# Five small reorderings in a one-core cross-attention, recurrence and feed-forward kernel

**Trace summary.** One profiled execution on the slowest core, in us unless ns is written; L12 is line 12 of the kernel. 1 busy time (PEld: TensorE's weight loads), 2 busy tenths in 40 slices (PEclk: granted clock), 3 DMA queues, 4 the chain that ended last, 5 costly groups with the idle time before them and its releaser, 6 DMA issues. The chain is left out here.

```text
span 666.8 us, 12973 instructions
## 1 busy us (share of the span) xinstructions
PE 650.5 (98%) x5696; PEld 344.6 (52%) x5696; DVE 320.4 (48%) x666; ACT 96.5 (14%) x164; POOL 78.4 (12%) x93
## 2 busy tenths in 40 slices
PE   9999999999999999999998999999999999999996
PEld 4488888874555545554555433433442443354442
DVE  2797458741865587557656611021111111111897
ACT  2312001212321000000002111011101110200221
POOL 1020010000003330233033000000000000030222
PEclk9999999999999999999999999999999999999999
DMA  8960000025149431031129999999999999999823
GB/s 340 417 236 1 3 2 1 1 97 252 46 148 401 198 125 31 34 127 63 32 101 364 365 393 422 414 358 370 382 403 375 401 402 345 420 383 413 347 112 126
DMA packets 28856, 157.57 MB, mean 236 GB/s; under 512 B 3744, under 2 KB 4992, under 8 KB 15488
## 3 DMA queue, kind: packets, MB, share of 16 engines
q1 hardware_dynamic: 24624, 147.73, 56.4%
q10 hardware_dynamic: 4176, 9.01, 3.6%
HBM read 144.67 MB, written 12.06 MB: 235 GB/s over the span
## 5 line engine op out<-in xcount | busy, mean ns | idle before, releaser
L1712 PE MATMUL ps<-mem 128*32 128x512 f32 x1024 | 131.2, 593 | 0.8 <-ACT mem L594 0.8
L1597 PE MATMUL ps<-mem 128*128 128x512 f32 x256 | 114.5, 594 | 0.0
L1420 PE MATMUL ps<-mem 128*128 128x256 f32 x448 | 100.2, 382 | 0.0
L594 ACT ACTIVATE mem<-ps 128x512 f32<-128x512 f32 (+1 forms) x83 | 45.6, 560 | 369.2 <-PE ps L1378 230.0
L1420 PEld LDWEIGHTS ps<-mem 128*128 128x128 f32 x448 | 84.1, 190 | 12.4 <-issue 1.0
L1392 PE MATMUL ps<-mem 128*128 128x512 f32 x192 | 86.8, 600 | 0.0
L1597 PEld LDWEIGHTS ps<-mem 128*128 128x128 f32 x256 | 47.1, 190 | 52.4 <-issue 52.1
L1257 DVE TENSOR_TENSOR mem<-ps,mem 128x512 f32<-128x512 f32 x16 | 11.1, 691 | 126.3 <-PE ps L1712 126.2
L1832 PE MATMUL ps<-mem 128*32 128x256 f32 x1024 | 65.4, 380 | 3.2 <-DMA mem<-in_L_ffn_d_w_dram 3.0
L1820 PE MATMUL ps<-mem 128*32 128x512 f32 x512 | 64.0, 594 | 0.7 <-DMA mem<-in_L_ffn_d_w_dram 0.7
L515 POOL TENSOR_TENSOR mem<-mem 128x1 f32<-128x1 f32 (+3 forms) x26 | 18.9, 726 | 385.1 <-DVE mem L1230 184.0
(11 more groups left out here) (163 smaller groups left out, 525.2 us busy)
## 6 DMA issues: line engine op xcount, KB each, us to landing
mem<-in_L_ffn_d_w_dram SPq DMA_DIRECT2D x85, 1024.0 KB, 8.3
mem<-in_x_dram SPq DMA_DIRECT2D x2, 2048.0 KB, 18.9
mem<-in_xT_dram SPq DMA_DIRECT2D x2, 2048.0 KB, 25.1
mem<-in_WqT_dram SPq DMA_DIRECT2D x4, 1024.0 KB, 23.9
mem<-in_WoT_dram SPq DMA_DIRECT2D x1, 4096.0 KB, 12.5
mem<-in_x_dram SPq DMA_DIRECT2D x8, 512.0 KB, 3.5
mem<-in_L_ffn_agg_w_dram SPq DMA_DIRECT2D x4, 1024.0 KB, 7.6
mem<-in_L_ffn_gate_w_dram SPq DMA_DIRECT2D x1, 4096.0 KB, 18.8
```

Of the source, the lines that this page charges most:

```text
L594: return nc.scalar.activation(dst, src, ACT.Copy)
L1420: last = nc.tensor.matmul(to, w[:, k, :], xs[:, k, :], start=k == 0, stop=k == QUAD - 1)
L1597: last = nc.tensor.matmul(bank(2 + n), oT[:, g, k, :], woT[:, k, n * BANK:(n + 1) * BANK], start=(k == 0), stop=(k == KD - 1))
L1712: last = nc.tensor.matmul(bank(4 + n)[r, :], zT[:, k, r], gw[:, k, n * BANK:(n + 1) * BANK], start=(k == 0), stop=(k == KD - 1))
```

**Starting point.**

- time, median of 3 runs: 664.57 us (663.95 to 664.83)
- profiled execution, its own time: 668.57 us
- its span: 666.8 us
- PE busy: 650.5 us (98%)
- VectorE busy: 320.4 us (48%)
- ScalarE busy: 96.5 us (14%)
- GpSimd busy: 78.4 us (12%)
- mean granted TensorE clock: 0.999 of full speed

**Reference program.**

```python
x = x + xattn(layernorm(x), ctx)                    # 16 heads, causal, Wq, Wkv_expand, Wout
x = x + ssm(layernorm(x), ...)                      # h = A*h + gamma*B u (complex, 128 states), y = Re(C h) + D*u
x = x + ffn(layernorm(x), ...)

def ffn(x):
    x_norm = layer_norm(x, in_gamma, in_beta)
    thought = x_norm[:, -1, :] @ agg_w + agg_b      # the last token of each sequence alone
    for _ in range(4):
        t = gelu(layer_norm(thought, pn_gamma, pn_beta) @ d1_w + d1_b)   # 1024 -> 4096
        thought = thought + (t @ d2_w + d2_b)                            # 4096 -> 1024
    broadcast = (thought @ bc_w + bc_b)[:, None, :]
    gate = sigmoid(x @ gate_w + gate_b)
    out = x + gate * broadcast
    return layer_norm(out, out_gamma, out_beta)
```

**Patch.** Five moves; no arithmetic is added or taken away.

- `last_weights` runs right behind `powers`, ahead of the attention of the second half of the tiles, into columns that `tT` takes over later.
- `gates` waits for bank A's copy ahead of a tile's first product and for bank B's copy ahead of the fifth (KD // 2 is 4).
- `minus_mean` of the last tile stands behind its `summed`, ahead of the finishing of tile 5 and the centring of tile 6.
- The last tile is stored in two halves, each behind its own half of `finish`.
- The first spreading product needs two of the four quarters of `bcast`, and waits for these two.

```diff
--- before.py
+++ after.py
@@ -146,7 +146,6 @@
         gate_bias = take(D, R_T)
         last_product = shaped(take(BANK, R_T + D), w=2, m=2 * BT, t=SQ)
         th_old = take(W4, R_T + D + BANK)
-        last_weight = shaped(take(2 * SQ, R_T + D + BANK + W4), w=2, t=SQ)
         h_last = shaped(take(2 * NB, R_T + D + BANK + W4 + 2 * SQ), c=2, b=NB)
         last_sum = shaped(take(4 * BT, R_T + D + BANK + W4 + 2 * SQ + 2 * NB), w=2, c=2, b=BT)
         row_pick = take(2 * NB - BT, R_T + D + BANK + W4 + 2 * SQ + 2 * NB + 4 * BT)
@@ -177,6 +176,7 @@
         mvz = shaped(take(2 * G), g=G, c=2)
         zscale = take(G)
         zshift = take(G)
+        last_weight = shaped(take(2 * SQ, top[0]), w=2, t=SQ)
         tT = shaped(take(2 * P), c=2, m=P)
 
         ring = [take(SLOT, R_T + (1 + i) * SLOT) for i in range(3)] + [take(SLOT, R_WKV + SLOT)]
@@ -477,10 +477,14 @@
             sp.wait_ge(bc_full, 1)
             for t in range(4, G):
                 bring_back(t)
-            for t in range(G):
+            for t in range(G - 1):
                 sp.wait_ge(fin_ready, 2 * t + 2)
                 sp.dma_start(out_t[t, :, :], x_back[:, t, :]).then_inc(out_done, 16)
-            sp.wait_ge(out_done, 16 * G)
+            for n in range(2):
+                h = slice(n * BANK, (n + 1) * BANK)
+                sp.wait_ge(fin_ready, 2 * (G - 1) + n + 1)
+                sp.dma_start(out_t[G - 1, :, h], x_back[:, G - 1, h]).then_inc(out_done, 16)
+            sp.wait_ge(out_done, 16 * (G + 1))
 
 
         @block.gpsimd
@@ -845,6 +849,19 @@
                     then(ts(apow[:, l, 1:2], col[13], 2.0, None, ALU.mult))
                     then(ts(apow[:, l, 2:3], col[13], -2.0, None, ALU.mult))
 
+            def last_weights():
+
+                nc.vector.memset(last_weight[:, 0, SQ - 1:SQ], 1.0)
+                then(nc.vector.memset(last_weight[:, 1, SQ - 1:SQ], 0.0))
+                for l in range(5):
+                    s = 2 ** l
+                    near, far = slice(SQ - s, SQ), slice(SQ - 2 * s, SQ - s)
+                    a, b, nb = (apow[:, l, i:i + 1] for i in range(3))
+                    re, im = last_weight[:, 0], last_weight[:, 1]
+                    then(ts(last_weight[:, :, far], last_weight[:, :, near], a, None, ALU.mult))
+                    chain.one(stt(re[:, far], im[:, near], nb, re[:, far], ALU.mult, ALU.add))
+                    then(stt(im[:, far], re[:, near], b, im[:, far], ALU.mult, ALU.add))
+
             def tile_stats(t):
                 if t % TG == 0:
                     dve.wait_ge(xs_in[t // TG], 16)
@@ -1077,6 +1094,7 @@
             quarter21(7)
             quarter12(7)
             powers()
+            last_weights()
 
             def residual(g, n):
 
@@ -1117,19 +1135,6 @@
                 dve.wait_ge(bu_evac, g + 2)
                 for l in range(5):
                     level(l)
-
-            def last_weights():
-
-                nc.vector.memset(last_weight[:, 0, SQ - 1:SQ], 1.0)
-                then(nc.vector.memset(last_weight[:, 1, SQ - 1:SQ], 0.0))
-                for l in range(5):
-                    s = 2 ** l
-                    near, far = slice(SQ - s, SQ), slice(SQ - 2 * s, SQ - s)
-                    a, b, nb = (apow[:, l, i:i + 1] for i in range(3))
-                    re, im = last_weight[:, 0], last_weight[:, 1]
-                    then(ts(last_weight[:, :, far], last_weight[:, :, near], a, None, ALU.mult))
-                    chain.one(stt(re[:, far], im[:, near], nb, re[:, far], ALU.mult, ALU.add))
-                    then(stt(im[:, far], re[:, near], b, im[:, far], ALU.mult, ALU.add))
 
             def last_state():
 
@@ -1204,8 +1209,6 @@
                 residual(g, 1)
                 if g < G - 1:
                     add_states(g - 1, g == 1)
-                if g == 2:
-                    last_weights()
                 if g == OLD:
                     z_variances(0, OLD)
             z_shifts(0, OLD, 1)
@@ -1304,7 +1307,8 @@
             for j in range(NJ):
                 r = slice(32 * j, 32 * j + 32)
                 last = tt(bcast[r, j, :], bank(6)[r, 0:W4], packed["bc_b"][r, :], ALU.add)
-            last.then_inc(bc_ready, 1)
+                if j % 2:
+                    last.then_inc(bc_ready, 1)
             gate_sum(G - 1, 1)
 
             def gated(t, n):
@@ -1354,11 +1358,12 @@
             for t in range(G):
                 if t + 1 < G:
                     gated(t + 1, 0)
-                minus_mean(t)
-                if t + 1 < G:
+                if t < G - 1:
+                    minus_mean(t)
                     gated(t + 1, 1)
-                if t + 1 < G:
                     summed(t + 1)
+                if t == G - 2:
+                    minus_mean(G - 1)
                 if t:
                     finish(t - 1)
                 centred(t)
@@ -1704,6 +1709,7 @@
                     gate_next[0] += 1
                     if u == 0:
                         pe.wait_ge(a_free, turned[t][0])
+                    if u == KD // 2:
                         pe.wait_ge(b_free, turned[t][1])
                     if k == 0:
                         pe.wait_ge(g_read, 2 * t + n + 1)
@@ -1849,10 +1855,11 @@
             gates(2)
 
 
-            pe.wait_ge(bc_ready, 1)
             pe.wait_ge(b_free, B.n)
             def broadcast(t):
                 for n in range(2):
+                    if t == 0:
+                        pe.wait_ge(bc_ready, n + 1)
                     if t >= 2:
                         pe.wait_ge(bb_read, 2 * t - 3 + n)
                     nc.tensor.matmul(bank(2 + 2 * (t % 2) + n), spread[:, t, :],
```

**Estimate beforehand.** TensorE was taken to bound the kernel up to the tail, there VectorE and finally the last store. 1.4 + 0.5 + 0.1 + 0.45 + 0.4 = 2.85 us gave 661.7, with a little eaten 661.9 us, range 660.9 to 663.5.

**After the run.** Change in run time: -0.44%.

With the change the kernel takes 662.93 us (median of 22 runs, 660.34 to 666.4); the kernel before, run beside it, took 665.73 us (22 runs). The ratio is 0.9956, 95% interval [0.9945, 0.9968]: 0.44% faster, about 2.9 us. The profiled execution took 663.85 us, its span is 662.1 us.

A forecast was written before the change was run, and what follows sets the result against it.

The forecast's parts named there:

- the term of the mean: Tail: an earlier mean lets the last tile's variance run beside the previous tile's finishing, removing VectorE's wait for GpSimd; 0.45 us.
- the weights: Attention, near 253 us: moving the last tokens' weights behind the powers removes TensorE's idle time for bank B's copy; 1.4 us.
- the store: End of the kernel: half the last store starts about 0.7 us earlier, of which perhaps 0.4 us is gained.
- the spreading: Tail: splitting the first spreading product gives at most 0.1 us, since gate products hold TensorE until nearly the same moment.
- The gates: At 362.10 us: the first four gate products needn't wait for ScalarE's second copy; about 0.5 us.
- The rival: Feed-forward stage: shifted weight loads meet TensorE worse, first two terms lost, 3.0 us of waits doubled; 666.6 us; slower 0.04.
- a little be eaten: Feed-forward stage: nearly tight weight loads take a little of the weights' and gates' gains, moving the forecast from 661.7 to 661.9 us.

**Why the prediction was right in its sum and wrong in some of its terms.**

The prediction gave 661.9 us, 2.7 us under the 664.57 then known, with 660.9 to 663.5 as its range; measured were 662.93 us, 2.8 us under the 665.73 of the runs beside it. The absolute time came out 1.0 us higher because the kernel before, known from three runs, took 1.2 us more in 22. That the two differences agree to 0.1 us is in part luck: the term of the mean was 0.34 us too large, those of the weights, the store and the spreading together 0.56 too small, and 0.36 us of TensorE's time ahead of 243 us went that no term had.

**The main cause is the order of VectorE's work ahead of a copy that TensorE waits for.** In the kernel before, the last tokens' weights stood ahead of the copy of bank B of tile 2, and TensorE waited for that copy. The prediction said that the wait goes whole when the weights go to idle time of VectorE. With that move alone the kernel took 663.55 us against 665.74 (0.38% less, interval 0.25% to 0.51%). With the weights merely put behind that copy instead of ahead of it, it took 663.74 us against 666.47 (0.42% less, 0.21% to 0.63%). So what paid was the order, and not the idle time at 150 us, where they went. The order cost that much because the weights were long in that place: 5.5 us, of which a GpSimd instruction beside them made up 2.1 (below); at 3.4 us, without that instruction, TensorE didn't wait.

**The term of the weights was too small: 1.4 us.** It was the idle time in the row of the waiting products, which is counted from the modelled end of the last one. From start to start of the output products around it the stretch fell from 13.00 to 11.32 us: 1.68 us. The rest is overlap that the row doesn't show: the 32 products with B take 3.73 us when they run on, and 1.05 and 2.94 us as groups of 8 and 24 around the wait, 0.26 us more. TensorE's shorter wait of 0.27 us at 203 us went as well, in both kernels that have the weights at 150 us (0.36 and 0.37 us from start to start), and stayed in the other six profiled ones.

**The prediction took the weights' length as given; it was not theirs.** The kernel before shows why they took 5.5 us (timeline):

```profile
247.25 2.35 POOL L545 TENSOR_TENSOR mem<-mem 128x1024 f32<-128x1024 f32 x1
247.26 2.36 DVE L1130 TENSOR_SCALAR mem<-mem 128x2 f32<-128x2 f32 x1
...
250.04 0.23 DVE L1130 TENSOR_SCALAR mem<-mem 128x4 f32<-128x4 f32 x1
```

An operation on two elements per partition took 2.36 us beside a GpSimd instruction of 2.35, and its neighbour on four took 0.23. With another form of VectorE's operation nothing changed (2.36 us again, 666.06 us against 665.74). With GpSimd's instruction taken away, which leaves out one addition of that tile, it took 0.23 us, the weights 3.4, and TensorE's wait was gone with the weights in their old place (663.98 us against 666.47). At 150 us no GpSimd instruction ran beside them, and there they took 3.4 us too.

The Trainium skill, "SBUF — State Buffer", section "Who interferes with whom", says that VectorE and GpSimd share a pair of ports, which an instruction holds to its end: VectorE contends for it in its two-port modes (copies and tensor_scalar can enter them) and, against a GpSimd instruction that reads SBUF but not against one that only writes, when it has two SBUF inputs. The trace agrees as far as GpSimd's TENSOR_TENSOR goes, which reads SBUF: the form with one tensor input and that with two were held for the same 2.36 us, to its end. That the form with one input ran in a two-port mode is inferred from this. What a GpSimd instruction that only writes does to the form with two inputs, no run here shows.

**The term of the mean was too large: 0.45 us predicted, 0.11 measured.** The prediction took VectorE's idle time ahead of the last finishing step, 0.46 us, as the gain, because the last tile's variance, made by ScalarE from the mean, would run beside the finishing of tile 6. It did so before already (659.27 us, beside the step that starts at 659.26); the earlier mean puts it beside the finishing of tile 5. The timeline of the kernel before (sum, finish of tile 5, centring and finish of tile 6):

```profile
655.37 1.29 DVE L1324 SCALAR_TENSOR_TENSOR mem<-mem 128x1024 f32<-128x1024 f32 x1
...
656.58 1.40 DVE L1347 SCALAR_TENSOR_TENSOR mem<-mem,ps 128x512 f32<-128x512 f32 x2
...
657.89 1.28 DVE L1338 SCALAR_TENSOR_TENSOR mem<-mem 128x1024 f32<-128x1024 f32 x1
...
659.26 1.41 DVE L1347 SCALAR_TENSOR_TENSOR mem<-mem,ps 128x512 f32<-128x512 f32 x2
```

And of the kernel after (sum, mean, finish of tile 5, centring and finish of tile 6):

```profile
651.36 1.28 DVE L1328 SCALAR_TENSOR_TENSOR mem<-mem 128x1024 f32<-128x1024 f32 x1
652.57 0.08 DVE L1328 DVE_READ_ACCUMULATOR mem<-mem 128x1 f32 x1
652.69 0.15 DVE L1336 TENSOR_SCALAR mem<-mem 128x1 f32<-128x1 f32 x1
652.81 1.41 DVE L1351 SCALAR_TENSOR_TENSOR mem<-mem,ps 128x512 f32<-128x512 f32 x2
654.13 1.28 DVE L1342 SCALAR_TENSOR_TENSOR mem<-mem 128x1024 f32<-128x1024 f32 x1
655.50 1.41 DVE L1351 SCALAR_TENSOR_TENSOR mem<-mem,ps 128x512 f32<-128x512 f32 x2
```

The mean now stands right behind the sum that it reads, and from the start of the sum to that of the next finish VectorE takes 1.45 us, where it took 1.21. In its old place, between a centring and the finish that waits for it, the mean cost nothing: from that centring to that finish are 1.37 us with the mean between them (657.89 to 659.26 before) and without it (654.13 to 655.50). The wait of 0.46 us is gone and the last step shortens by 0.36 us (from the finish of tile 6 to that of tile 7, 3.06 us before and 2.70 after), but 0.24 us are given back ahead of it.

**The store and the spreading were a little too small:** 0.4 us predicted and 0.58 measured from the last finish to the end; 0.1 predicted and 0.20 measured ahead of the first spreading product. With the three changes of the tail alone (mean, store, spreading) all three steps came out the same in the trace (0.6 us for the store, 0.1 for the mean, 0.2 for the spreading), and the time was 665.16 us against 665.74 (ratio 0.9983, 0.9960 to 1.0006), which can't be told from no change.

**The gates:** 0.5 us predicted for waiting for one copy instead of two, 0.54 measured at that place; alone it changed the time by nothing that could be told (665.95 us against 665.74; ratio 1.0000, 0.9984 to 1.0016), so whether these 0.5 us reach the end is not shown.

**The rival, that loads of weights bound the feed-forward stage and eat what is gained ahead of it,** is refuted for the weights by the kernel with them alone: it was 2.2 us faster, and its waits for loads were 2.0 us. The prediction read 3.0 us of such waits in the kernel before and left out a second row of 0.7; in the kernel after they were 4.3 us, not twice 3.7, and the stage took 0.11 us longer. The prediction let a little be eaten, 0.2 us. That can't be judged: in the eight profiles this stage took between 239.2 and 242.7 us, with 1.2 to 4.3 us of waits for loads, and no order with the changes.

What stays open: the three kernels that lose the wait for the copy (weights at 150 us, weights behind the copy, GpSimd's instruction taken away) were 0.38%, 0.42% and 0.54% faster, where 1.68 us are 0.25%, and 0.31% with the 0.37 us ahead of 243 us that the first also lost. For the last of them, where GpSimd also has less to do, the interval (0.32% to 0.76%) leaves 0.25% out, and no row shows where the rest comes from.

**What to carry to other kernels.**

When the busiest engine waits for a copy, look at what stands ahead of that copy in the other engine's order: putting work that nobody needs yet behind the copy was worth as much here, within the intervals, as finding idle time for it. Compare the duration of each small instruction there with what the same instruction takes elsewhere: it may be held. Size a wait from start to start of the instructions around it. Before counting an idle gap at the end as gain, ask what the moved instruction hid behind in its old place: a small one between two dependent steps may have been free, and directly behind its own input it isn't.

**What the runs showed of the hardware that was not expected.**

A VectorE instruction of 0.23 us took 2.36 us beside a GpSimd TENSOR_TENSOR, in two forms, with neither row marked as waiting: the time stands in its duration, not as idle time, so a list of waits doesn't show it. Statistics of a tile beside GpSimd's other TENSOR_TENSOR were not held: two in 1.29 us.

The same hold stands once more in both kernels, ahead of another copy of bank B. In the kernel after, a TENSOR_SCALAR that takes 0.17 us at its other place (two elements instead of six) takes 2.35 beside GpSimd, and TensorE then idles 0.48 us for the copy; none of the five moves touches this place, and no run took the hold away there (timeline):

```profile
350.10 2.35 POOL L547 TENSOR_TENSOR mem<-mem 128x1024 f32<-128x1024 f32 x1 [0.93 <-DVE mem L810]
350.13 2.35 DVE L1183 TENSOR_SCALAR mem<-mem 128x6 f32<-128x6 f32 x1
...
353.12 2.94 PE L1662 MATMUL ps<-mem 128*128 128x128 f32 x24 [0.48 <-DVE mem L801]
```

In the profiled execution of the kernel with the tail's changes alone (669.16 us), a load that ScalarE waited for landed late and TensorE idled 2.46 us before 361.25 us, where it idles 0.8 to 0.9 in the others. Behind it the granted clock was 0.50 from 363.7 to 367 us, the lower of its two levels, and 1.00 from 368.5 us on: the same 16 gate products took 3.64 us instead of 1.92.

In the kernel before, VectorE stood 0.47 us between the last normalized weights of the attention and their transposition, and TensorE's wait of 0.27 us at 203 us followed from it in time (timeline before, and after below it):

```profile
195.28 2.85 DVE L970 STREAM_TRANSPOSE mem<-mem 32x512 f32<-32x512 f32 x4 [0.47 <-DVE mem L960]
```

```profile
193.69 2.85 DVE L987 STREAM_TRANSPOSE mem<-mem 32x512 f32<-32x512 f32 x4
```

It is gone in both kernels that have 17 more VectorE instructions (the weights) ahead of it, and there in the other six profiled ones (0.45 to 0.47 us). Its cause was not looked for.
